# A Mamba scan with an expert stage: squares summed on TensorE, GpSimd's small work moved, C sum split anew, residual ring

### Which function is being tuned?

```python
var = mean(x*x); xn = x * rsqrt(var + 1e-06) * norm_w          # x is already layer-normed (eps 1e-05)
proj = xn @ W_in.T; x_branch, gate = split(proj)
xc = silu(conv4(x_branch)); dt = soft_clamp(softplus(xc @ W_dt.T + b_dt))
Bp, Cp = xc @ W_B.T, xc @ W_C.T
def step(h, t):                                                 # h: 8 x 256 x 16, 512 steps
    h = h * exp(soft_clamp(dt*A)) + dt * Bp * xc
    nrm = sqrt(sum(h*h, over channels and states)); fac = minimum(20/(nrm+1e-08), 1)
    h = where(t % 10 == 0, h*fac, h)                            # every tenth step
    y = einsum('bdn,bn->bd', h, Cp) + D * xc
x = x + LN(x) + scale * (y * silu(gate)) @ W_out.T
# experts: argmax of softmax(LN(x) @ Wg), 256 places each
out = x + gate_value * relu(rows @ w1[e]) @ w2[e]               # tokens past the places keep x
```

### What was edited?

TensorE sums the squares: eight matmuls of 32 columns, with a selector per batch as weights, put 8 x 32 sums into PSUM, and VectorE's copy becomes a reduction; VectorE's `sum_squares` is gone. `c_last` leaves two states instead of one, and TensorE adds both. The LayerNorm's eleven small steps become six. They, and `make_u(v1, 0)`, now come ahead of `products`; `out_pool` stands between its halves. Once in a window TensorE does a matmul whose result is not used (`keep_clock`). In the expert stage ScalarE copies the residual half out of the gather ring, gathers go out six experts ahead instead of four, and each scatter is issued ahead of the next gather.

```diff
@@ experts, GpSimd
             def gather(e):
+                at_least(pool, xeT_done, e - WR + 1)
+                at_least(pool, xxe_ready, e - WR + 1)
...
-            for e in range(WR):
+            for e in range(AHEAD):
                 gather(e)
...
                 pool.wait_ge(fin_made, e + 1)
-                if e + WR < E:
-                    gather(e + WR)
                 scatter(e)
+                if e + AHEAD < E:
+                    gather(e + AHEAD)
@@ experts, ScalarE
+            def keep_xx(e, k):
+                at_least(act, fin_made, e - WR + 1)
+                act.copy(xxe[:, k], xs[:, k, :, DM:2 * DM]).then_inc(xxe_ready, 1)
...
-            with act.Fori(1, E // 2 - 1) as g:
-                turn_in(2 * g + 1, 1)
-                relu(2 * g, 0)
-                turn_in(2 * g + 2, 0)
-                relu(2 * g + 1, 1)
...
+            with act.Fori(0, E // WR - 1) as g:
+                for k in range(3, WR + 3):
+                    turn_in(WR * g + k + 1, (k + 1) % 2)
+                    relu(WR * g + k, k % 2)
+                    keep_xx(WR * g + k + 1, (k + 1) % WR)
@@ experts, VectorE
                 dve.wait_ge(down_done, e + 1)
+                dve.wait_ge(xxe_ready, e + 1)
...
-                                                   scalar=gs[:, bass.ds(CT * e + t, 1)], in1=xs[:, k, t, DM:2 * DM],
+                                                   scalar=gs[:, bass.ds(CT * e + t, 1)], in1=xxe[:, k, t, :],
@@ ln_pool, GpSimd
-                    step(pool.tensor_tensor(ve, mv[:, :, 1], eps_ln[:], ALU.add))
-                    step(pool.tensor_tensor(rstd, ve, neghalf_e[:], ALU.pow))
-                    step(pool.tensor_tensor(q, rstd, rstd, ALU.mult))
+                    step(pool.tensor_tensor(lnp[:, 6:8, :], mv[:, :, 1].unsqueeze(1).to_broadcast([P, 2, TILES]),
+                                            eps2[:], ALU.add))
+                    step(pool.tensor_tensor(lnp[:, 0, :], lnp[:, 6, :], neghalf_e[:], ALU.pow))
                 elif part == 1:
-                    step(pool.tensor_tensor(q2, q, mv[:, :, 1], ALU.mult))
-                    step(pool.tensor_tensor(q3, q2, eps_rms[:], ALU.add))
-                    step(pool.tensor_tensor(r2, q3, neghalf_e[:], ALU.pow))
+                    step(pool.tensor_tensor(lnp[:, 1, :], lnp[:, 7, :], neghalf_e[:], ALU.pow))
+                    step(pool.tensor_tensor(nmean, mv[:, :, 0], minus4[:], ALU.mult))
...
@@ c_last, GpSimd
-                pool.tensor_tensor(a, a, b, ALU.add).then_inc(cp_step, 1)
-                pool.wait_ge(cp_step, 2 * S + 2)
-                a, b = m[:, :, 0:B, :], m[:, :, B:2 * B, :]
                 pool.tensor_tensor(a, a, b, ALU.add).then_inc(cp_done, 1)
@@ GpSimd, order in a segment
-                if S + 1 < NSEG:
-                    products(S + 1)
                 if v2 < NWIN:
...
-                if s == 3 and 0 <= o < NWIN - 2:
-                    out_pool(o)
                 if s == 4 and v1 < NWIN:
                     make_u(v1, 0)
                 if S + 1 < NSEG:
+                    products(S + 1, [0])
+                    if s == 3 and 0 <= o < NWIN - 2:
+                        out_pool(o)
+                    products(S + 1, [1])
                     root(S + 1)
@@ VectorE
-            def sum_squares(k):
-                dve.wait_ge(sq_done, 2 * k + 1)
-                dve.tensor_reduce(s_p[:], sqb[:].rearrange("p (b r) -> p b r", b=B), AX_X,
-                                  ALU.add).then_inc(red_done, 1)
             def take_norm(k):
                 dve.wait_ge(nrm_done, k + 1)
-                dve.tensor_copy(s8[:], ps[0:B, YB, NCOL:NCOL + 1]).then_inc(s8_ready, 1)
+                dve.tensor_reduce(s8[:], ps[0:B, YB, NCOL:NCOL + H * NST], AX_X, ALU.add).then_inc(s8_ready, 1)
...
                 scan(S, 0)
+                if s == 3 and 0 <= o < NWIN - 2:
+                    out_stats(o)
                 scan(S, 1)
...
-                if not last:
-                    sum_squares(S + 1)
@@ TensorE
             def norm_sum(k):
-                pe.wait_ge(red_done, k + 1)
-                at_least(pe, h0_ready, k)
-                pe.matmul(ps[0:B, YB, NCOL:NCOL + 1], s_p[:], bound_w[:], start=True, stop=True).then_inc(nrm_done, 1)
+                pe.wait_ge(sq_done, 2 * k + 1)
+                at_least(pe, yg_done, k - 1)
...
+                for b in range(B):
+                    ins = pe.matmul(ps[0:B, YB, NCOL:NCOL + H * NST], sel[:, b, :], sqb[:, b * H * NST:(b + 1) * H * NST],
+                                    start=(b == 0), stop=(b == B - 1))
+                ins.then_inc(nrm_done, 1)
+            def keep_clock():
+                pe.matmul(bank(PA), ones_w[:], wT[:, 0:4, :].rearrange("p k c -> p (k c)"), start=True, stop=True)
...
-                sum_states(S, CP0, CP0 + 1)
+                sum_states(S, CP0, CP0 + 2)
...
                 if s == 1 and prep:
                     project_bc(v1, 0)
+                    keep_clock()
```

More of the change, by code:

```diff
@@ L22 @@
 RING = 3
-LNK = 11
+LNK = 6
+EPS_LN, EPS_RMS = 1e-5, 1e-6
 NO_TOKEN = 65536.0
@@ L85, in mamba_moe @@
         ident = sb("ident", [P, P])
-        bound_w = sb("bound_w", [P, 1])
+        sel = sb("sel", [P, B, B])
         ones_w = sb("ones_w", [P, P])
@@ L98, in mamba_moe @@
         half_e = sb("half_e", [B, 1])
-        eps_rms = sb("eps_rms", [P, TILES])
-        eps_ln = sb("eps_ln", [P, TILES])
+        eps2 = sb("eps2", [P, 2, TILES])
+        eps_ln = eps2[:, 0, :]
         ones4 = sb("ones4", [P, TILES])
@@ L118, in mamba_moe @@
         sqb = sb("sqb", [P, ROWS])
-        s_p = sb("s_p", [P, B])
+        b0s = sb("b0s", [P, B])
         s8 = sb("s8", [B, 1])
@@ L142, in mamba_moe @@
         bsb = sb("bsb", [P, SPW, B, SEG])
-        b0s = s_p
         b0b = sb("b0b", [P, NST, B])
@@ L158, in mamba_moe @@
         NCOL = FCOL + B
-        LCOL = NCOL + B
+        LCOL = NCOL + H * NST
         def cols(t, hf):
@@ L206, in mamba_moe @@
         exp_done = sem("exp_done"); bm_done = sem("bm_done"); gscan = sem("gscan")
-        sq_done = sem("sq_done"); nrm_done = sem("nrm_done"); red_done = sem("red_done")
+        sq_done = sem("sq_done"); nrm_done = sem("nrm_done")
         s8_ready = sem("s8_ready"); fac_done = sem("fac_done")
@@ L256, in mamba_moe @@
         fin, o = take(z, o, WR, CT, DM)
+        xxe, o = take(z, o, WR, CT, DM)
+        AHEAD = 6
         xTs, o = take(z, o, 2, CAP)
@@ L302, in mamba_moe @@
         relu_a = sem("relu_a"); relu_b = sem("relu_b"); down_done = sem("down_done")
-        fin_made = sem("fin_made")
+        fin_made = sem("fin_made"); xxe_ready = sem("xxe_ready")
         LOCH = 4
@@ L370, in act_tail @@
             relu(0, 0)
+            keep_xx(0, 0)
+            keep_xx(1, 1)
             turn_in(2, 0)
             relu(1, 1)
-            with act.Fori(1, E // 2 - 1) as g:
-                turn_in(2 * g + 1, 1)
-                relu(2 * g, 0)
-                turn_in(2 * g + 2, 0)
-                relu(2 * g + 1, 1)
-            turn_in(E - 1, 1)
-            relu(E - 2, 0)
+            keep_xx(2, 2)
+            turn_in(3, 1)
+            relu(2, 0)
+            keep_xx(3, 3)
+            with act.Fori(0, E // WR - 1) as g:
[3 more added lines that the diff above has]
+                    keep_xx(WR * g + k + 1, (k + 1) % WR)
             relu(E - 1, 1)
@@ L727, in _ @@
                                pattern=[[-1, P]], channel_multiplier=1).then_inc(const_pool, 1)
-            rstd, q, q2, q3, r2, r12, a1, nmean, nm12, ve = (lnp[:, k, :] for k in range(10))
+            a1, nmean = lnp[:, 4, :], lnp[:, 5, :]
             def ln_pool(v, part):
@@ L735, in ln_pool @@
                     at_least(pool, xn_ready, v)
-                n = [3 * part]
+                n = [2 * part]
                 def step(ins):
@@ L743, in ln_pool @@
                 if part == 0:
-                    step(pool.tensor_tensor(ve, mv[:, :, 1], eps_ln[:], ALU.add))
-                    step(pool.tensor_tensor(rstd, ve, neghalf_e[:], ALU.pow))
-                    step(pool.tensor_tensor(q, rstd, rstd, ALU.mult))
+                    step(pool.tensor_tensor(lnp[:, 6:8, :], mv[:, :, 1].unsqueeze(1).to_broadcast([P, 2, TILES]),
+                                            eps2[:], ALU.add))
+                    step(pool.tensor_tensor(lnp[:, 0, :], lnp[:, 6, :], neghalf_e[:], ALU.pow))
                 elif part == 1:
-                    step(pool.tensor_tensor(q2, q, mv[:, :, 1], ALU.mult))
-                    step(pool.tensor_tensor(q3, q2, eps_rms[:], ALU.add))
-                    step(pool.tensor_tensor(r2, q3, neghalf_e[:], ALU.pow))
-                else:
[L752 to L756, removed]
+                    step(pool.tensor_tensor(lnp[:, 1, :], lnp[:, 7, :], neghalf_e[:], ALU.pow))
+                    step(pool.tensor_tensor(nmean, mv[:, :, 0], minus4[:], ALU.mult))
+                else:
```

(58 more changed lines are left out.)

### Where does the old version spend its time?

How to read it: one execution, slowest core, us unless ns; L and a number is a source line. 1 busy time by engine, 2 the same in 40 slices (tenths; PEclk the granted TensorE clock), 3 DMA queues, 4 the chain that set the end, 5 groups by cost and what they waited for, 6 DMA issues and landing times.

```text
span 826.3 us, 11009 instructions
## 1 busy us (share of the span) xinstructions
PE 630.3 (76%) x3072; PEld 453.8 (55%) x3072; DVE 622.5 (75%) x996; ACT 569.0 (69%) x1173; POOL 629.0 (76%) x698
## 2 busy tenths in 40 slices
PE   0846798789888888988888897899877871487665
PEld 0412565466665665656556564666566761376554
DVE  3335989899989988998999998999998864722121
ACT  1289889889898988989898898899888611021110
POOL 1335989989998998899899989899898730465653
PEclk9977989999998999999999899999978896599897
DMA  3341132134313413432341251343223024154440
GB/s 98 105 140 70 54 122 98 44 112 120 98 48 114 129 48 112 122 98 82 100 140 49 75 174 45 98 121 98 88 77 102 11 51 134 30 145 132 140 131 24
DMA packets 59908, 78.05 MB, mean 94 GB/s; under 512 B 13592, under 2 KB 46434, under 8 KB 59818
## 3 DMA queue, kind: packets, MB, share of 16 engines
q1 hardware_dynamic: 57290, 71.31, 28.4%
q0 software_dynamic: 2560, 6.08, 2.5%
HBM read 65.43 MB, written 14.25 MB: 96 GB/s over the span
## 4 chain that ended last, share of the span: by engine, by line
PE 29%; POOL 22%; DVE 18%; issue 16%; ACT 8%; DMA 4%; another core or an unknown queue 1%; POOLq 0%; DVEq 0%; SPq 0%; ACTq 0%
POOL h L778 10%; PE ps L1484 10%; DVE h L1225 7%; ACT z L996 4%; PE ps L1478 3%; PE ps L1390 3%; PE ps L523 3%; DVE h L1233 3%; POOL h L789 3%; PE ps L535 2%; DMA z<-rows_d,gidx 2%; DMA xt<-in_L_attn_x_dram 2%; PE ps L1433 2%; POOL h L793 2%; POOL nrm L800 2%
## 5 line engine op out<-in xcount | busy, mean ns | idle before, releaser
L1225 DVE TENSOR_TENSOR_SCAN h<-ps,h 128x902 f32<-128x902 f32 x208 | 322.7, 1604 | 16.5 <-ACT ps L892 9.6
L778 POOL TENSOR_TENSOR h<-u,scr 128x640 f32<-128x640 f32 x208 | 297.9, 1465 | 0.6
L996 ACT ACTIVATE z<-dtb,asc 128x240 f32<-128x240 f32 x576 | 236.4, 484 | 0.1
L1484 PEld LDWEIGHTS ps<-h,ident 128*128 128x128 f32 x1352 | 210.3, 209 | 28.2 <-issue 15.2
L1484 PE MATMUL ps<-h,ident 128*128 128x160 f32 x1352 | 215.6, 322 | 6.2 <-DVE h L1233 3.8
L892 ACT ACTIVATE ps<-z 128x820 f32<-128x820 f32 x208 | 141.7, 700 | 45.8 <-DVE h L1225 44.9
L1233 DVE TENSOR_TENSOR h<-h,ps 128x960 f32<-128x960 f32 (+1 forms) x163 | 125.9, 779 | 3.5 <-issue 1.8
L1478 PE MATMUL ps<-cdg,ones_w 128*128 128x480 f32 x208 | 111.2, 627 | 0.0
L1390 PE MATMUL ps<-xnT,wT 128*128 128x488 f32 x144 | 82.0, 689 | 1.2 <-DVE wT L1266 0.8
L789 POOL TENSOR_TENSOR h<-h,scr 128x640 f32<-128x640 f32 x52 | 74.3, 1429 | 3.4 <-DVE h L1225 3.4
L800 POOL TENSOR_TENSOR nrm<-s,half_e 8x1 f32<-8x1 f32 x52 | 28.3, 544 | 49.7 <-DVE s L1188 48.5
(11 more groups left out here) (167 smaller groups left out, 922.9 us busy)
## 6 DMA issues: line engine op xcount, KB each, us to landing
scr<-b_d SPq DMA_DIRECT2D x52, 640.0 KB, 4.3
scr<-c_d SPq DMA_DIRECT2D x52, 160.0 KB, 4.1
z<-in_L_ffn_w_dram SPq DMA_DIRECT2D x32, 256.0 KB
cdg<-cdg_d SPq DMA_DIRECT2D x52, 45.0 KB
xx_d<-xx SPq DMA_DIRECT2D x9, 256.0 KB, 2.0
xxr<-xx_d SPq DMA_DIRECT2D x9, 256.0 KB, 2.7
rows_d<-h2b SPq DMA_DIRECT2D x16, 120.0 KB, 2.0
rows_d<-xxr SPq DMA_DIRECT2D x16, 120.0 KB, 2.2
```

The lines of the kernel that those rows point to most:

```text
L778: pool.tensor_tensor(o.rearrange("p (n b) t -> p n b t", b=B), us.unsqueeze(1).to_broadcast([P, nn, B, SEG]), bb[:, S % RING, n0 * BS:(n0 ...
L996: ins = act.activation(zrow[:, k, :, t0:t1], dtb[:, v % 2, hf, :].rearrange("p (b c) -> p b c", b=B)[:, :, 1 + t0:1 + t1], ACT.Tanh, scale ...
L1225: dve.tensor_tensor_scan(hs, region(G)[:, 0:(r1 - r0) * SLOT], hs, 0.0, ALU.mult, ALU.add).then_inc(gscan, 1)
L1484: pe.matmul(ps[:, YB, 0:H * BS], ident[:], hr[:, :, n * B:(n + 1) * B, 0:SEG], start=(n == 0), stop=False)
```

### What were the times without the change?

| what | value |
|---|---|
| median of three runs | 827.29 us (826.13 to 828.73) |
| profiled execution: time, span | 828.01 us, 826.3 us |
| granted TensorE clock, mean | 0.896 |
| busy: PE, DVE, ACT, POOL | 630.3, 622.5, 569.0, 629.0 us |
| chain that ended last | PE 29%, POOL 22%, DVE 18%, issue 16%, ACT 8%, DMA 4% |
| LayerNorm steps on GpSimd, one window | 0.22, 1.02, 0.71; 0.19, 0.20, 1.53; five of about 0.20 us |
| one `products` (four of L778) | 5.7 us |
| 26 records of L1484 at full clock | 3.69 us |
| the 16 experts, first gather to the end | about 717 to 826 us |

### What was predicted before the run?

No engine was taken as full; the limit changes inside a window, GpSimd ending the first two segments and TensorE the third. 827 less 20 (windows), 1 (start) and 14 (experts) gives 792 us, range 773 to 814.

### What happened to the run time?

New time over old: 0.9742, so faster.

| | before | after |
|---|---|---|
| median, ten runs each | 827.14 us | 805.49 us |
| ratio, after to before | | 0.9742 (0.9712 to 0.9771) |
| profiled execution: time, span | 828.01, 826.3 us | 798.29, 796.3 us |
| granted TensorE clock, mean | 0.896 | 0.925 |

The account below looks back on a forecast made before the run.

Parts of the forecast that it names:

- a window gains 2.5 us: Scan loop: gains 1.1 + 1.1 + 0.5 + 0.6 less 0.8 us per window, 20 us over eight windows.
- a loss of 0.8: Fourth and fifth segments of a window: added TensorE work costs 0.4 us in each.
- GpSimd ends last in the first two segments: First two segments of a window: GpSimd's work delays the root; shortening it gains 1.1 us in each.
- 0.5 us in the sixth segment: Sixth segment of a window: it also follows GpSimd, so the shorter work gains 0.5 us.
- the third segment gains 1.5 us from the clock: Third segment: at full clock, second projection and sum of states gain about 1.5 us, less about 0.9 for added work.
- the fourth and fifth lose 0.4 each: Fourth and fifth segments, where TensorE or VectorE sets the end: added matmuls cost 0.4 us each.
- eight small matmuls take 1.1 us: Norm: loses VectorE's 0.42 us sum, gains eight overlapped matmuls, 1.1 us, and 0.3 for the added state.
- the way to the slower side: Restart of all 52 segments: matmuls take full 1.6 us, delay 1 us, gathers gain little: 835 us; slower 0.06.
- the start saves about 1 us: Start of the kernel: about 1 us saved.
- the expert stage gains 14 us: Expert stage: gathers two experts earlier and scatters issued first gain near 14 us.
- half of two waits: Expert stage: half the sum of TensorE's 25.4 us gather wait and VectorE's 8.0 us scatter wait goes, near 14.
- GpSimd's own issuing: Expert stage: GpSimd's issuing limits next, so only half of the waits' sum, near 14 us, goes.

### Why the prediction came out right, and where its sum was wrong

The main cause is one chain with two costs. Before, GpSimd finished its work ahead of the root 1.3 us after the norm was there, in the first two segments of each window. That is the first cost: these segments took 11.58 and 11.56 us, and 10.59 and 10.53 after. In the second segment TensorE stood idle 1.64 us meanwhile, behind 0.91 us in which it had waited for VectorE's sum. Its granted clock then fell to 1.2 GHz around the start of the third segment and once more in the fourth, in each of six windows. That is the second cost: a fourth segment took 13.57 us before, 12.05 to 12.06 after where the clock held, 13.47 where it fell.

The change attacks this chain twice: GpSimd's work is shorter (one add of the C sum and five LayerNorm steps are gone), and TensorE has more to do (eight matmuls for the squares and one whose result is not used). With both undone the kernel took 820.17 us, 0.9930 of the time before, against 0.9742 with both: 0.0188 of 827 us, 15.5 of the 21 us. Either alone brings most of it: from 0.9930, the shorter GpSimd work alone brought 0.9776, TensorE's added matmuls alone 0.9794, and neither interval reaches that of 0.9930. So no part, undone by itself, cost more than about 4 us. Which of TensorE's two additions does its share was not run apart with GpSimd's long work.

The rest, 0.7%, is what remained with both undone. That kernel keeps the new expert stage, which ran 106.7 us there against 111.2 before, and the new order on GpSimd, which cost nothing measurable when undone alone.

The Trainium skill, "TensorE: Matmul & The Clock Gate", section "What's actually happening", says that "the default state is throttled, and activity releases the throttle". The traces agree in direction: in the 350 us of five windows TensorE was busy 301 us at a mean granted clock of 0.94 before and with both parts undone, 306 us at 0.98 with GpSimd's work shorter alone, 311 us at 0.99 with TensorE's additions alone, and 324 us at 0.99 with both.

Point by point:

- Forecast: faster, 792 us, from 773 to 814. Measured: 805.49. The direction and the range held; the gain was 21 us, not 35. Of the difference, the expert stage is 8.5 us (5.5 gained, not 14); the rest lies in the scan loop, where 15.5 us of the median gain hang on the two parts above and 20 were forecast.
- Forecast: a window gains 2.5 us. What came: in the quick profiled execution it gained 3.3 and the loop 21.4 us, near the forecast, but that is luck. The first two segments gave 2.0 of the 2.2 us counted there; the third and the sixth gave 0.3 of 1.1; and the fourth and fifth, counted as a loss of 0.8, gained 1.0.
- Forecast: GpSimd ends last in the first two segments, 1.1 us to be had in each. What came: right in size, 11.58 to 10.59 and 11.56 to 10.53 us. What failed is adding this up as if the window kept it: with GpSimd's long work put back alone, those segments returned to 11.5 us, but the third shortened by 0.6 us, because ScalarE's decays, late by 0.92 us in the kernel after, were on time again, and the kernel took 807.91 us.
- Forecast: 0.5 us in the sixth segment. What came: 0.14 us. GpSimd was not last there: before, it had finished 0.3 to 1.5 us ahead of the root, waiting for the norm, in five windows of six.
- Forecast: the third segment gains 1.5 us from the clock, paid for by the unused matmul; the fourth and fifth lose 0.4 each. What came: the clock did rise, and in the sixth window the second projection went from 2.00 to 1.09 us, but the third segment gained only 0.2 us, since ScalarE's decays came last instead. The clock paid in the fourth segment, 13.57 to 12.53 us, where a loss was forecast, and the fifth stayed as it was (10.91 and 10.97). And the unused matmul was not needed: without it the kernel took 805.66 us.
- Forecast: eight small matmuls take 1.1 us, so the norm comes later. What came: they took 0.63 us, and from the end of the squares to the root's input it is 0.90 us, 1.07 before. With the sum back on VectorE the time was 805.03 us, the same. So the way to the slower side, a restart later by 1 us in all 52 segments, did not come about; its 835 us did not follow from its own words either, since 1 us in 52 segments is 52 us.
- Forecast: the start saves about 1 us. What came: the first scan began at 67.2 us before and 63.6 after. In the kernels with parts undone it began at 63.9 to 66.6, so the size is not fixed by these traces.
- Forecast: the expert stage gains 14 us, half of two waits. What came: this is the term that was mis-sized most, and half of 25.4 and 8.0 us would be 16.7. The stages of the profiled executions differ by 5.5 us, and with the old ring put back the stage took 110.8 us and the kernel 807.00. The wait for gathers did go, 25.4 to 1.5 us, but it was taken as time: TensorE now stood idle at its two products instead, 15.7 us against 0.8, and was busy 78.2 us against 74.9 at a lower granted clock (0.84, 0.87 before). VectorE's wait for an earlier scatter only went from 8.0 to 6.2 us. GpSimd's own issuing, which the forecast named as the next limit, was not it: two gathers and two scatters of an expert take 4 x (1.02 + 0.30 us to the next) = 5.3 us, 85 us for sixteen, of a stage of 105.7, and GpSimd still waited 15.7 us for VectorE's adds. Of TensorE's idle time 9.4 us, at the second product, are for no wait that the profile shows, so what limits the stage now stays open.

Not settled: why the same kernel after takes from 798 to 808 us. The granted clock goes with it (0.925 in the quickest, 0.916 to 0.918 in the slowest), which suggests that the clock falls more often in some executions; nothing was tried that fixes it. Nor is it settled why the clock falls in some fourth segments and not in others: with the same idle stretches there (1.32 and 0.72 us) it fell in two windows of six in the kernel after and in four without the unused matmul. What the new ring alone is worth in the whole time is 0 to 8 us by the medians; by its stage it is about 5.

### What carries over to other kernels?

When one late engine leaves TensorE idle, look for the loss in two places: the wait, and slower matmuls in the segments after it. Two parts of a change can each cure the same thing; undoing them singly then shows next to nothing, and only undoing both does. Before adding up gains by segment, ask which engine is next in each: here ScalarE took back 0.6 us in every window. And a wait that goes is not yet time won: in the experts 23.9 us of waiting for gathers went, and 5.5 us of time.

### What did the runs show of the hardware?

- In the kernel before, TensorE's granted clock fell from 2.4 to 1.2 GHz twice in each of windows two to seven, though no idle stretch ahead of it in the two segments was longer than 1.65 us: around the start of the third segment, behind 0.91 and 1.64 us, and in the fourth, behind 1.60 and 1.17 us. With TensorE's added matmuls and GpSimd's long work the stretches ahead of the third were 0.46 and 0.72 us in the fifth window, and the first of the two falls was gone in all six.
- A fourth segment in which the clock fell took 13.2 to 14.1 us, one in which it held 12.0 to 12.2, in the nine kernels.
- A LayerNorm power of 128 x 4 numbers on GpSimd takes 1.02 us where an add of the same shape takes 0.20; the C add that was dropped took 0.54 us for 128 x 160. One such power in the kernel before took 1.53 us.
- Eight float32 matmuls with eight-column weights and 32 moving columns take 0.63 us, 39 ns for each of their sixteen records; a single one with one column took 0.20 us.
